# Self-attention one iteration nearer to its scores: turned probabilities, projection, norm and turned rows moved up, projections of x in the first two iterations

**Profile.** How to read it: one execution, slowest core, us unless ns; L and a number is a source line. 1 busy time by engine, 2 the same in 40 slices (tenths; PEclk the granted TensorE clock), 3 DMA queues, 4 the chain that set the end, 5 groups by cost and what they waited for, 6 DMA issues and landing times. The chain is left out here.

```text
span 1176.8 us, 52692 instructions
## 1 busy us (share of the span) xinstructions
PE 1140.5 (97%) x23164; PEld 814.8 (69%) x23164; DVE 798.1 (68%) x2090; ACT 538.3 (46%) x764; POOL 383.4 (33%) x773
## 2 busy tenths in 40 slices
PE   6999899999999999999999999999997999999998
PEld 3566588778888888888888888888884545445443
DVE  3699788878888888888888888888842221514223
ACT  1455355555555555555555555555552221303110
POOL 2576432232223222322232233223201342524343
PEclk9999899999999999999999999999997999999999
DMA  8500054445544554555454545444200000000000
GB/s 245 142 7 2 19 159 137 139 136 174 152 139 135 149 140 134 155 146 146 135 146 132 136 131 148 129 134 137 71 4 1 1 1 1 16 1 8 8 6 27
DMA packets 90832, 112.53 MB, mean 96 GB/s; under 512 B 10428, under 2 KB 89468, under 8 KB 90620
## 3 DMA queue, kind: packets, MB, share of 16 engines
q1 hardware_dynamic: 90620, 109.30, 32.8%
HBM read 107.45 MB, written 1.84 MB: 93 GB/s over the span
## 5 line engine op out<-in xcount | busy, mean ns | idle before, releaser
L633 DVE TENSOR_REDUCE mx<-ps 112x1 f32<-112x500 f32 (+1 forms) x768 | 486.7, 655 | 120.5 <-PE ps L618 114.3
L1012 ACT ACTIVATE probsT<-ps 125x1008 f32<-125x1008 f32 (+1 forms) x384 | 376.1, 979 | 322.1 <-PE ps L850 322.1
L618 PE MATMUL ps<-ctxT,qbd 32*112 32x500 f32 x1536 | 448.0, 624 | 3.9 <-POOL ctx_ones L794 3.9
L837 PE MATMUL ps<-qbd,ctxT 32*125 32x112 f32 x6144 | 439.8, 280 | 0.0
L837 PEld LDWEIGHTS ps<-qbd,ctxT 32*125 32x125 f32 x6144 | 368.8, 184 | 1.1
L870 PEld LDWEIGHTS ps<-probsT,ctx_ones 125*32 125x32 f32 x12288 | 174.2, 109 | 89.9 <-issue 89.5
L870 PE MATMUL ps<-probsT,ctx_ones 125*32 125x56 f32 x12288 | 231.6, 216 | 2.0 <-issue 1.7
L850 PE MATMUL ps<-mT,sel_masked 32*125 32x504 f32 (+1 forms) x768 | 180.4, 462 | 0.0
L666 POOL TENSOR_TENSOR nm_split<-nm,unit 112x4 fp32r<-112x4 f32 x64 | 14.0, 218 | 439.9 <-DVE nm L646 439.8
L618 PEld LDWEIGHTS ps<-ctxT,qbd 32*112 32x112 f32 x1536 | 128.3, 170 | 40.3 <-DVE mx L633 5.9
L1476 DVE TENSOR_TENSOR gated<-silu,ps 128x448 f32<-128x448 f32 (+1 forms) x48 | 29.8, 621 | 137.5 <-ACT silu L1381 137.4
(11 more groups left out here) (135 smaller groups left out, 1046.2 us busy)
## 6 DMA issues: line engine op xcount, KB each, us to landing
ctxT<-in_ctxT SPq DMA_DIRECT2D x192, 250.0 KB, 4.9
ctxN<-in_ctx SPq DMA_DIRECT2D x32, 1500.0 KB
xT<-in_xT SPq DMA_DIRECT2D x4, 448.0 KB, 7.0
X<-in_x SPq DMA_DIRECT2D x2, 896.0 KB
out<-X1T SPq DMA_DIRECT2D x32, 56.0 KB
w<-in_w13T SPq DMA_DIRECT2D x1, 1536.0 KB, 7.4
b<-in_b13T SPq DMA_DIRECT2D x8, 96.0 KB, 3.3
w<-in_w2T SPq DMA_DIRECT2D x1, 640.0 KB, 5.5
```

Source lines behind the costliest of these rows:

```text
L618: nc.tensor.matmul(a["ps"][0:PR, bank, 0:UN], a["qbd"][rows, npar, k, :, :].rearrange("p h n -> p (h n)"), a["cT"][rows, npar, k, u * UN:( ...
L633: nc.vector.reduce_max(mx[:, p, u:u + 1], ps[0:PR, bank, 0:free], AX.X).then_inc(a["unit_max"], 1)
L837: nc.tensor.matmul(ps[0:KT, 2 * (h % 2) + j, o + t * PR:o + (t + 1) * PR], cT[rows, par, k, at:at + KT], qbd[rows, par, k, :, :].rearrange ...
L1012: nc.scalar.activation(pT[:, h % 6, :, 0:cols], ps[0:KT, bank:bank + 2, 0:cols], ACT.Exp).then_inc(s_ex, 1)
```

**Starting point.**

| what | value |
|---|---|
| time, median of 3 runs | 1178.46 us (1177.96 to 1178.96) |
| profiled execution | 1178.58 us, span 1176.8 us, granted clock 0.99 |
| PE busy in the span | 1140.5 us (97%) |
| DVE busy in the span | 798.1 us (68%) |
| ACT, POOL busy in the span | 538.3 us (46%), 383.4 us (33%) |
| stretch 65 to 80 us: PE, DVE, ACT, POOL busy | 15.00, 14.62, 8.32, 11.03 us of 15 |
| stretch 80 to 95 us: PE, DVE, ACT, POOL busy | 15.00, 14.59, 7.53, 11.03 us of 15 |

**Computes.**

```python
q = (hidden_states @ Wq.T).reshape(b, t, H, D).transpose(0, 2, 1, 3)
k = hidden_states @ Wk.T
v = hidden_states @ Wv.T
q = apply_rope(q)
k = apply_rope(k[:, None])
v = v[:, None]
scores = jnp.einsum('bhqd,bokd->bhqk', q, k) * scaling
causal = jnp.tril(jnp.ones((t, t), dtype=bool))
scores = jnp.where(causal[None, None], scores, -jnp.inf)
probs = jax.nn.softmax(scores, axis=-1)
attn = jnp.einsum('bhqk,bokd->bhqd', probs, v)
attn = attn.transpose(0, 2, 1, 3).reshape(b, t, HID)
return attn @ Wo.T
...
x = _layernorm(x + _L0_attn_ref(x, L0_attn_Wq, L0_attn_Wk, L0_attn_Wv, L0_attn_Wo), axis=-1)
```

**Change tried.** The turning of probabilities, the attending with them and the copies that belong to them act in iteration i on group i-2 instead of i-3; the projection, the norm and the deviation on group i-3 instead of i-4; the turned rows on group i-4 instead of i-5. The loops of TensorE and ScalarE lose an iteration. Chunks 1 and 2 of the projection of x are both made in iteration 0 and chunk 3 in iteration 1. Exponential, sum and normed probabilities stay at group i-1. No operation is added or dropped.

```diff
--- before.py
+++ after.py
@@ -207,8 +207,8 @@
 
                 def own_values(g):
 
-                    if g >= 4:
-                        pe.wait_ge(s_at, g - 3)
+                    if g >= 3:
+                        pe.wait_ge(s_at, g - 2)
                     if g == 0:
                         pe.wait_ge(s_wo, 32)
                         pe.wait_ge(s_z, 3)
@@ -258,7 +258,7 @@
 
                 def attend(g):
 
-                    pe.wait_ge(s_vs, min(g + 4, GR))
+                    pe.wait_ge(s_vs, min(g + 3, GR))
                     pe.wait_ge(s_pt, (g + 1) * 2)
                     for hp in range(NP):
                         for b in range(2):
@@ -308,25 +308,28 @@
                 pe.wait_ge(s_w, 32)
                 pe.wait_ge(s_rope, 1)
                 project(0)
-                for i in range(GR + 6):
+                for i in range(GR + 5):
+                    if 0 <= i - 2 < GR:
+                        turn_probs(i - 2)
                     if 0 <= i - 3 < GR:
-                        turn_probs(i - 3)
-                    if 0 <= i - 4 < GR:
-                        project_out(i - 4)
+                        project_out(i - 3)
                     if i < GR:
                         own_values(i)
                         scores(i)
-                    if 1 <= i + 1 < NCH:
-                        project(i + 1)
+                    if i == 0:
+                        project(1)
+                        project(2)
+                    if i == 1:
+                        project(3)
                     h = LEAD + 2 * (i - GR)
                     if LEAD <= h < HR:
                         first_scores(h)
-                    if 0 <= i - 3 < GR:
-                        attend(i - 3)
+                    if 0 <= i - 2 < GR:
+                        attend(i - 2)
                     if LEAD <= h < HR - 1:
                         first_scores(h + 1)
-                    if 0 <= i - 5 < GR:
-                        turn_rows(i - 5)
+                    if 0 <= i - 4 < GR:
+                        turn_rows(i - 4)
                 pe.wait_ge(s_x1t, GR * KD)
                 pe.wait_ge(a["sel_ready"], 3)
                 turn_split(nc, a, pe, 0, True)
@@ -413,16 +416,16 @@
 
                 for i in range(GR + 5):
                     h = LEAD + 2 * (i - GR)
-                    if 0 <= i - 4 < GR:
-                        moments(i - 4)
+                    if 0 <= i - 3 < GR:
+                        moments(i - 3)
                     if 0 <= i - 1 < GR:
                         total(i - 1)
                     if i < GR:
                         maximum(i)
                     if LEAD <= h < HR:
                         first_maxima(h)
-                    if 0 <= i - 4 < GR:
-                        apply(i - 4)
+                    if 0 <= i - 3 < GR:
+                        apply(i - 3)
                     if i < GR:
                         shift(i)
                     if LEAD <= h < HR - 1:
@@ -480,19 +483,22 @@
                             ACT.Copy).then_inc(s_x1t, 1)
 
                 copy_projected(0)
-                for i in range(GR + 6):
-                    if 0 <= i - 3 < GR:
-                        copy_probs(i - 3)
+                for i in range(GR + 5):
+                    if 0 <= i - 2 < GR:
+                        copy_probs(i - 2)
                     if i < GR:
                         copy_values(i)
                     if 0 <= i - 1 < GR:
                         exponential(i - 1)
-                    if 1 <= i + 1 < NCH:
-                        copy_projected(i + 1)
-                    if 0 <= i - 3 < GR:
-                        copy_attended(i - 3)
-                    if 0 <= i - 5 < GR:
-                        copy_rows(i - 5)
+                    if i == 0:
+                        copy_projected(1)
+                        copy_projected(2)
+                    if i == 1:
+                        copy_projected(3)
+                    if 0 <= i - 2 < GR:
+                        copy_attended(i - 2)
+                    if 0 <= i - 4 < GR:
+                        copy_rows(i - 4)
                 act.wait_ge(a["sel_ready"], 1)
                 place_turned(nc, a, act, 0, 0)
 
@@ -535,8 +541,8 @@
                 for i in range(GR + 4):
                     if i + 1 < GR:
                         block_keys(i + 1)
-                    if 0 <= i - 4 < GR:
-                        deviation(i - 4)
+                    if 0 <= i - 3 < GR:
+                        deviation(i - 3)
                     if 0 <= i - 1 < GR:
                         normed(i - 1)
                     if i == GR - 3:
```

**Estimate beforehand.** The prediction took a chain from each turning through the norming to the next to bound rounds at 6.9 us; +20.5 for rounds, -1.2 at the start and +1 at the end made +20 us, so 1198.5 us, range 1191 to 1204.

**Outcome.** Change in run time: +2.0%.

The changed kernel takes 1201.78 us (median of 5 runs, 1200.56 to 1202.65) against 1178.89 us (5 runs, 1177.96 to 1179.29): a ratio of 1.0195, 95% interval 1.0184 to 1.0205, so 22.9 us slower. The profiled execution has a span of 1198.8 us, 22.0 us more than before.

What follows compares the result with a forecast made beforehand.

Steps and rivals of the forecast that it cites:

- The chain that it named: Self-attention rounds: each turning waits for the norming behind the turning before, so a round takes 6.9 us instead of 5.42.
- three terms: Self-attention block: +20.5 us for its rounds, -1.2 at its start, +1 at its end, together +20 us.
- The rounds: Turnings of groups 1 to 15: 13 rounds of 6.9 us and a last of 6.6, 96.3 instead of 75.8: +20.5.
- The start: Block start: first turning moves from 40.95 to about 38.2 us, a 6.0 us round brings the second to 44.2: -1.2.
- The tail: Block end: last rows follow one iteration nearer, but VectorE's held-back cross-attention maxima need more behind the last turning: +1 us.
- The other side: Self-attention rounds: engines run far enough ahead, only the earlier first turning counts, about 1176 us; chance of faster 0.03.

**Why the prediction was right.**

The forecast was 1198.5 us with a range of 1191 to 1204 and a slower kernel as the likeliest case; measured were 1201.78 us against 1178.89. The chain that it named is the cause; of its three terms the one for the end of the block was mis-sized.

**The main cause.** Turning the probabilities of group i-2 instead of i-3, with the norming left at group i-1, lets each turning wait for a norming that itself waits, by the order of calls, for the turning before it. One pass of this chain goes from the turning over the output projection and the own values on TensorE, the copy of the values and the exponential on ScalarE, the sum and the reciprocal on VectorE and the norming on GpSimd to the next turning. The round grew from 5.42 to 6.80 us on the mean of 14, +19.4 of the +22.1 us of the block. The prediction gave this chain 6.9 us by adding up one pass in the trace of before (6.79 us and an estimated handover of 0.1), where it was there but slack (two iterations, some 11 us in all, to cover it); steady rounds measured 6.83, with a handover of 0.05 (the norming ends at 92.38 us, the turning starts at 92.43). TensorE was to idle some 1.4 us a round; it was busy 5.73 of 6.83 us, so 1.1. With the norming cut from 1.69 to 0.94 us, by norming half of the heads and leaving out the others, the round fell by the same 0.75 us to 6.08 (one run, 1189.7 us). With the output projection put ahead of the turning, and nothing else changed, the kernel took 1192.45 us; with the exponential put ahead of the copies alone it took 1193.87 us, and with both 1191.86. In the two with the projection ahead a round of 6.35 us was left, now set by TensorE itself, which waits 0.81 us for the copy of the attended rows before it projects and turns.

**The rounds.** Predicted +20.5 us (13 rounds of 6.9 and a last one of 6.6 us), measured +19.4; the last round took 6.39.

**The start.** Predicted -1.2 us, since the first turning no longer follows the values and scores of group 2; measured -0.8, the first turning at 38.57 us (forecast 38.2) instead of 40.95 and the second at 44.60 (forecast 44.2) instead of 45.37. The moved projections of x alone, with the old lags, gave 1178.17 us against 1179.10, ratio 0.9991 (0.9982 to 1.0001): nothing to be had there, and nothing lost.

**The tail is the term that was mis-sized.** The prediction gave about +1 us behind the last turning, for first maxima of cross-attention held back. It was +3.5 us: 16.39 us against 12.88 from the last turning to the next block. VectorE was busy 13.39 us in it instead of 12.08, which is the predicted part (+1.3), and idle 3.0 us instead of 0.8. Of that idle time 1.35 us is one wait for the last scores. Timeline of the changed kernel, PE being TensorE and DVE VectorE:

```profile
148.68 3.24 PE L624 MATMUL ps<-ctxT,qbd 32*112 32x500 f32 x8
...
152.47 2.01 PE L624 MATMUL ps<-ctxT,qbd 32*112 32x500 f32 x4
...
154.51 0.62 DVE L639 TENSOR_REDUCE mx<-ps 112x1 f32<-112x445 f32 x1 [1.35 <-PE ps L624]
```

Stretches of the changed kernel (start and end, length, then busy us of PE, PEld, DVE, ACT and POOL with the number of instructions, the granted clock, DMA share and GB/s):

```profile
151.00:152.00 1.00, 1.00 (x4) 0.20 (x3) 1.00 (x4) 0.00 (x0) 0.41 (x2) 0.85 0.06 16
152.00:153.00 1.00, 1.00 (x4) 0.59 (x6) 1.00 (x2) 0.42 (x2) 0.00 (x0) 0.50 0.00 0
```

The granted clock was 1.00 up to 151 us, 0.85 in 151 to 152 and 0.50, which is 1.2 GHz, from 152 on. In the kernel before it was 1.00 until 132 us and fell just at the end of the block. The last four of these matmuls took 2.01 us where four took 1.09 us at the full clock (135.32 us in the same trace), some 0.9 us on the path (an estimate from these rows). The rest of the idle time is two waits of 0.6 us for the projection, which the prediction left out, and small ones. What part of the 3.5 us the clock carries was not tested by itself. The same stretch took 12.87 us with the moved projections of x alone, 14.6 and 14.7 us in the two kernels with the output projection ahead of the turning, 15.8 us with half of the heads normed and 16.6 us with the exponential alone ahead.

**The other side.** The price named for it, about 1176 us if the chain did not bind, rested on engines that run ahead. They can't: each loop works its calls in order, and the chain crosses all four in one iteration.

The Trainium skill, page "Perfetto Trace Analysis", section "Optimization Strategy", advises to find the gaps on the engine of interest, the semaphore that ends each and the instruction that updates it. That is what was read here: the gap before the weights of the turning, 1.34 us in every steady round, ended by the norming. The same section of the Trainium skill says that a gap which repeats can mean too little room, as by too few buffers, for the next tile. Here the trace doesn't bear that out: with the output projection called ahead of the turning and no buffer added, the wait for the norming went from the steady rounds (a gap of 0.81 us for the attended rows took its place).

**What to carry to other kernels.**

Before a stage of a software pipeline is moved nearer to its source, follow the instructions from the stage back to itself, through program order as well as through data, and add up one pass from the trace; divided by the iterations that it may take, it is the least round. Spare iterations in a pipeline look like waste, but where the engines are nearly full (5.4 us of work in a round) and the pass is longer (6.8 us), the one that looks spare hides the difference. If a step may be brought nearer only at this price, the order of calls inside the iteration is a place to look, and each swap has to be read again for the wait that it makes itself. Here it was not enough: the swaps gave 8 to 10 of the 22.9 us back, and none came near the kernel before (1191.86 us at best, against 1179.10). Whether some order makes the nearer step pay was not shown.

**What the runs showed of the hardware.**

- VectorE's apply of the layer norm (128x256, L384 before and L387 after) took 1.19 us in the rounds where it met the norming of probabilities on GpSimd, before the change as after it, and 0.47 us with that norming cut to half of the heads; at 122.41 us of the kernel before, with no norming under way, it took 0.48. In the changed kernel it ended about 0.3 us behind the norming (91.47 + 1.18 = 92.65 against 90.69 + 1.69 = 92.38). The Trainium skill, page "SBUF — State Buffer", section "Who interferes with whom", says that a VectorE instruction with two inputs in SBUF contends with a GpSimd instruction that reads SBUF, and that the order of issue decides which of the two is blocked. The trace agrees: y and rs come from SBUF, the norming started first, and 0.7 us went. Off the chain as it is, and paid before the change too, this cost is not what the change lost.
- In all five kernels with steady rounds above 6 us, the changed one and four experiments, the granted clock fell while the block still ran: from 1.00 to 0.50 between 151 and 152 us in the changed kernel (next block at 156.21), within 144 to 146 us in the two with the projection ahead (next block at 147.08, and at 146.72 with the exponential ahead too), within 142 to 144 with the exponential ahead alone (148.16), within 140 to 142 with half the norming (144.19). Where TensorE had been full, it fell only at the block's end: 0.88 in 132 to 134 us before (next block at 134.09), and 1.00 until 134 with the moved projections alone (133.84). In the rounds TensorE was busy 79.14 of 95.22 us in the changed kernel and 75.84 of 75.84 in the one before. That the gaps brought the earlier fall on is not shown.
